# Small tables on the ScalarE queue, a new order of the last two pairs, filler matmuls, states in reading order, and fp32 replication in a fused vision-tower kernel

## What was changed

The eight small tables are issued by ScalarE instead of SyncE. The first fold runs over the input chunks in the outer loop and keeps six accumulators in three banks; w3 comes in three contiguous parts, and the Abs, Exp and Ln of lambda stand behind its six copies. The last pair's values and keys change places with those of the pair before in the queue and on TensorE, and the own projection and the mix of the last group are moved. Matmuls whose product is not used (`keep_busy`, 128 columns, bf16) are added before the parts of the last two pairs' keys and behind seven steps of the last group. The step size is computed in two halves in two banks; the split into bf16 parts and the stacking go, and the replication is an fp32 matmul over 32 rows. `y_buf` is written with the token innermost, so that rows leave in the order (image, token), and the store and a permuted identity put them back. The batches of tiles are 2, 2, 4, 4, 4, 4, 2, 2 instead of 2, 4, 4, 4, 4, 4, 2.

```diff
+BUSY_PAIR = 30
+BUSY_BURST = 14
+BUSY_BEHIND = {"mix": 10, "attn_turn": 6, "project": 38, "token_turn": 6, "step_size": 8, "output": 36, "quant_turn": 4}
-        starts = [0, *range(SCAN_TILES // 2, NT, SCAN_TILES), NT]
+        starts = [0, SCAN_TILES // 2, *range(SCAN_TILES, NT, SCAN_TILES), NT - SCAN_TILES // 2, NT]
-    hooks += [["token_turn"], ["step_size", "split"]] + wait + [["stack"]]
+    hooks += [["token_turn"], ["step_size", "split"]] + 2 * wait
...
+    last = ends[final]
+    order.append(("own", 0, last))
+    for part in range(3):
+        order.append(("v", part, final - 1))
+        if part == 1:
+            order.append(("place", 0, final - 1))
+        hook()
+    order.append(("copy_v", 0, final - 1))
+    order.append(("copy_own", 0, last))
+    order.append(("mix", 0, last))
+    hook()
+    order.append(("kq", 0, final))
+    hook()
+    order.append(("mix", 1, last))
+    order.append(("kq", 1, final))
+    order.append(("copy_kq", 0, final))
+    order.append(("v", 0, final))
+    order.append(("turn", 0, final))
+    order.append(("v", 1, final))
+    order.append(("score", 0, final))
+    order.append(("v", 2, final))
+    order.append(("copy_v", 0, final))
+    order.append(("place", 0, final))
+    order.append(("mix", 2, last))
...
-            for i in range(2):
-                cols = slice(i * KT // 2 * 128, (i + 1) * KT // 2 * 128)
-                sp.dma_start(w3t[:, :, cols], a["w3t"][:, :, cols]).then_inc(w3_loaded[i], 16)
-            for dst, src in small:
-                sp.dma_start(dst, src).then_inc(small_loaded, 16)
+            for i in range(3):
+                chunks = slice(2 * i, 2 * i + 2)
+                sp.dma_start(w3t[:, chunks, :], a["w3t"][:, chunks, :]).then_inc(w3_loaded[i], 16)
...
+                if n == NPAIR - 1:
+                    load_values(n - 1)
+                if n < NPAIR:
+                    if n == RING - 1:
+                        sp.wait_ge(fold_ps, KT)
+                    elif n >= RING:
+                        sp.wait_ge(kq_done, n - RING + 1)
+                    for i in range(2):
+                        at = ((n % RING) * 3 + i) * PIECE
+                        sp.dma_start(ring[:, at:at + PIECE], a["wkq"][n, i]).then_inc(kq_loaded[n % RING][i], 16)
+                if n not in (0, RING, NPAIR - 1):
+                    load_values(n - 1)
...
+            def first_fold():
+                for j in range(KT):
+                    if j % 2 == 0:
+                        pe.wait_ge(w3_loaded[j // 2], 16)
+                    for i in range(KT):
+                        last = mm(ps_w[i // 2][:, i % 2 * D:(i % 2 + 1) * D], w3t[:, j, i * 128:(i + 1) * 128], w4[:, j, :],
+                                  j == 0 and i % 2 == 0, j == KT - 1)
...
+            def keep_busy(bank, count):
+                for _ in range(count):
+                    mm(bank[:, BANK - 128:BANK], identb[:, :], identb[:, :], False, False)
...
                 if part < 2:
+                    if n >= BUSY_PAIR:
+                        keep_busy(ps_kq, BUSY_BURST)
                     pe.wait_ge(kq_loaded[n % RING][part], 16 * (n // RING + 1))
...
-                return [ps_w[1][0:DH, h * g.M:(h + 1) * g.M] for h in range(2)]
+                return [bank[0:DH, 0:g.M] for bank in STEP_BANKS]
...
-                    pe.wait_ge(stacked, 3 * (g.g + 1))
+                    pe.wait_ge(delta_ready, 2 * g.g + 1)
+                elif g.batches[i][0] == NT // 2:
+                    pe.wait_ge(delta_ready, 2 * g.g + 2)
...
-                    last = mm(ps_w[i % 3][:, cols], stack_spread[:, q, :], d_stack[:, at:at + g.M], True, True)
+                    rows = slice(QUAD * third, QUAD * (third + 1))
+                    last = mm(ps_w[i % 3][:, cols], spread[rows, q, :], delta[rows, h * g.M:(h + 1) * g.M], True, True)
...
-                    mm(ps_o[0:g.M, 0:D], ident[0:g.M, 0:g.M], resid[0:g.M, :], True, False)
+                    mm(ps_o[0:g.M, 0:D], by_row[:, :], resid[0:g.M, :], True, False)
...
+                if n is GROUPS[-1] and step in BUSY_BEHIND and not (step == "mix" and i < 2) and not (step == "output" and i < n.nb - 1):
+                    keep_busy(ps_kq, BUSY_BEHIND[step])
...
+            for dst, src in small:
+                act.dma_start(dst, src).then_inc(small_loaded, 16)
...
-                act.dma_start(out[OWN * n.t0:OWN * n.t0 + n.M, :], o_sb[0:n.M, :]).then_inc(stored, 16)
+                act.dma_start(out[OWN * n.t0:OWN * n.t0 + n.M, :].rearrange("(t b) d -> b t d", b=OWN),
+                              o_sb[0:n.M, :]).then_inc(stored, 16)
...
-                v.tensor_tensor(y_buf[:, j0 * g.M:j1 * g.M].rearrange("p (j t b) -> p j b t", t=g.T, b=OWN),
+                v.tensor_tensor(y_buf[:, j0 * g.M:j1 * g.M].rearrange("p (j b t) -> p j b t", t=g.T, b=OWN),
                                 in_tiles(segments(h_buf, g, j0, j1)[:, :, 1:]), c,
                                 ALU.mult).wait_op(scanned, g.b0 + i + 1, "sem-ge").then_inc(y_ready, 1)
```

More of the change, by code:

```diff
@@ L45 @@
 SCAN_LAG = 2
+BUSY_PAIR = 30
+BUSY_BURST = 14
+BUSY_BEHIND = {"mix": 10, "attn_turn": 6, "project": 38, "token_turn": 6, "step_size": 8, "output": 36, "quant_turn": 4}
 SCAN_TILES = BANK // (max(GROUP_PAIRS) * 2 * OWN)
-assert sum(GROUP_PAIRS) == NPAIR and max(GROUP_PAIRS) * 2 * OWN <= 128 and not any(n % 2 for n in GROUP_PAIRS)
+assert SCAN_TILES == QUAD // CT and set(GROUP_PAIRS) == {8} and sum(GROUP_PAIRS) == NPAIR and max(GROUP_PAIRS) * 2 * OWN <= 128 and not any(n % 2 for n in GROUP_PAIRS)
 class Group:
@@ L101, in schedule, with hook @@
     ends = {g.last: g for g in GROUPS if g.np}
-    for n in range(NPAIR + 1):
+    final = NPAIR - 1
+    def hook():
+        if waiting:
+            order.extend(waiting.pop(0))
+    for n in range(final):
         if n == CLASS_AT:
@@ L105, in schedule @@
         for part in range(3):
-            if n < NPAIR:
-                order.append(("kq", part, n))
-            if part == 0 and n + 1 in ends:
+            order.append(("kq", part, n))
+            if part == 0 and n + 1 in ends and n + 1 < final:
                 order.append(("own", 0, ends[n + 1]))
@@ L113, in schedule @@
                 order.append(("mix", 0, ends[n - 1]))
-            if part == 2 and n < NPAIR:
+            if part == 2:
                 order.append(("copy_kq", 0, n))
-                if n + 1 in ends:
+                if n + 1 in ends and n + 1 < final:
                     order.append(("copy_own", 0, ends[n + 1]))
-            if waiting and n < NPAIR:
-                order += waiting.pop(0)
+            hook()
         for part in range(3):
@@ L122, in schedule @@
                 order.append(("v", part, n - 1))
-            if part == 0 and n < NPAIR:
+            if part == 0:
                 order.append(("turn", 0, n))
@@ L126, in schedule @@
                 order.append(("copy_v", 0, n - 1))
-            if part == 1 and n < NPAIR:
+            if part == 1:
                 order.append(("score", 0, n))
             if part == 2 and n - 1 in ends:
[L130 to L135, removed]
+                order += [("mix", 1, ends[n - 1]), ("mix", 2, ends[n - 1])]
+                waiting += group_hooks(ends[n - 1])
+            hook()
[3 more added lines that the diff above has]
+        order.append(("v", part, final - 1))
+        if part == 1:
+            order.append(("place", 0, final - 1))
[3 more added lines that the diff above has]
+    order.append(("mix", 0, last))
+    hook()
+    order.append(("kq", 0, final))
+    hook()
+    order.append(("mix", 1, last))
[9 more added lines that the diff above has]
+    order.append(("mix", 2, last))
+    for hook in waiting + group_hooks(last):
         order += hook
@@ L284, in vit_tower @@
             sem(s) for s in ("w4_loaded", "w2_loaded", "w1_loaded", "w0_loaded", "p1_loaded", "wout_loaded"))
-        w3_loaded = [sem(f"w3_loaded{i}") for i in range(2)]
+        w3_loaded = [sem(f"w3_loaded{i}") for i in range(3)]
         kq_loaded, v_loaded = ([[sem(f"{name}{s}{i}") for i in range(2)] for s in range(RING)] for name in ("kq_loaded", "v_loaded"))
@@ L307, in vit_tower @@
                              "dexp_ready", "dln_ready"))
-        delta_ready, part0_ready, rest_ready, part1_ready, parts_ready = (
-            sem(s) for s in ("delta_ready", "part0_ready", "rest_ready", "part1_ready", "parts_ready"))
-        stacked, part_sum, joined = (sem(s) for s in ("stacked", "part_sum", "joined"))
+        delta_ready, part_sum, joined = (sem(s) for s in ("delta_ready", "part_sum", "joined"))
         rep_ps, input_ready, decay_ready, carry_ready, scanned, y_ready, y_used = (
@@ L339, in _, with load_values @@
         def _(sp):
-            sp.dma_start(w4, a["w4"]).then_inc(w4_loaded, 16)
-            for i in range(2):
-                cols = slice(i * KT // 2 * 128, (i + 1) * KT // 2 * 128)
```

(111 more changed lines are left out.)

35 lines of the change are left out of this document (20 added, 15 removed).

## The program it belongs to

```python
# tokenizer: 64 patches n, batch b = 64 images, 768 inputs each, 192 outputs
q, k, v = (einsum('bnf,nfd->bnd', flat, W) + b  for W in Wq, Wk, Wv)     # a weight per patch
scores  = einsum('bnd,cnd->nbc', q, k) / sqrt(192)                       # images against images
attn    = einsum('nbc,cnd->bnd', softmax(scores), v)
att     = layernorm(attn) * ln_g + ln_b + flat @ p1_w + p1_b
h       = (((att@w0+b0)@w1+b1)@w2+b2)@w3+b3)@w4+b4 + att@p2_w + p2_b      # no nonlinearity between
tokens  = concat(cls, softmax(h, axis=2))                                # 65 tokens of 192
# selective scan over the tokens, 192 channels x 16 states
x       = layernorm(tokens)
delta   = softplus(x @ Wd.T + bd);  B = x @ WB.T;  C = x @ WC.T
h_t     = exp(-delta_t*lam) * h_{t-1} + delta_t*B_t;   y_t = h_t * C_t
tokens += y.reshape(.., 192*16) @ Wout.T + bout
out     = tokens + (int8(layernorm(tokens)/0.02) @ weight_t) * EFF + bias
```

## Baseline

| item | value |
|---|---|
| median of runs | 482.1 us |
| profiled execution | 481.98 us |
| its span (slowest core, 5) | 480.1 us; the cores 476.7 to 480.1 |
| PE, DVE, ACT busy | 82%, 30%, 22% of the span |
| HBM read | 138.12 MB |
| 16 to 20 us | DMA share 1.02, 186 GB/s |
| 40 to 60 us | DMA share 1.00, 331 GB/s |
| 428 to 430 us | DMA share 0.50, PE clock 0.50 |
| 432 to 434 us | DMA share 0.03, PE clock 0.50 |
| 450 to 460 us | DMA share 0.00, PE clock 0.50, PE busy 5.79 us, DVE 7.00 us |
| 460 to 470 us | DMA share 0.01, PE clock 0.91, PE busy 7.14 us, DVE 9.96 us |

### Profiler output for the unedited kernel

The page is one execution under the profiler, slowest core; times in us unless marked ns, Lnnn a source line. Parts: engine busy times, 40 slices in busy tenths (PEclk is TensorE's granted clock), DMA queues, the critical chain, the costliest instruction groups (busy, mean ns, idle before and its releaser), DMA issues.

```text
span 480.1 us, 10924 instructions; the slowest of 8 cores (476.7 to 480.1 us)
## 1 busy us (share of the span) xinstructions
PE 391.5 (82%) x4520; PEld 293.1 (61%) x4520; DVE 142.2 (30%) x383; ACT 104.9 (22%) x356; POOL 26.0 (5%) x94
## 2 busy tenths in 40 slices
PE   0699999798875979997759699997596999968473
PEld 0699977575644656865546477775454777745462
DVE  3000011132200318920102159311012594102395
ACT  1011111143110126311101164111011540201450
POOL 0000010000100010000000200000002000000100
PEclk9899999799987989998969789999697899969578
DMA  6999999999999999999999999999999999970000
GB/s 196 264 317 335 316 328 324 331 335 321 331 336 330 331 333 331 336 329 319 336 329 331 334 334 324 341 330 317 339 342 331 325 336 321 333 240 4 1 1 8
DMA packets 25030, 139.22 MB, mean 290 GB/s; under 512 B 2883, under 2 KB 5718, under 8 KB 16406
## 3 DMA queue, kind: packets, MB, share of 16 engines
q1 hardware_dynamic: 24390, 138.13, 87.6%
q10 hardware_dynamic: 592, 0.40, 0.3%
HBM read 138.12 MB, written 0.40 MB: 288 GB/s over the span
## 4 chain that ended last, share of the span: by engine, by line
PE 38%; DMA 29%; SPq 22%; DVE 4%; ACT 3%; issue 3%; POOL 1%; POOLq 0%; ACTq 0%; DVEq 0%
DMA ring<-in_wkq 27%; PE ps_w L386 13%; PE ps_kq L386 10%; SPq L368 8%; PE ps_o L386 7%; SPq L374 6%; PE ps_v L386 5%; SPq L357 4%; SPq L380 3%; DMA bffn_bc<-in_bffn 3%; ACT d_stack L757 2%; PE ps_att L386 1%; DVE work L979 1%; DVE work L969 1%; SPq L345 1%
## 5 line engine op out<-in xcount | busy, mean ns | idle before, releaser
L386 PE MATMUL ps_kq<-ring,xring 128*8 128x96 f32 (+1 forms) x2304 | 132.7, 307 | 49.4 <-DMA ring<-in_wkq 49.1
L386 PEld LDWEIGHTS ps_kq<-ring,xring 128*8 128x8 f32 (+1 forms) x2304 | 96.8, 117 | 72.5 <-issue 65.0
L386 PE MATMUL ps_v<-ring,xring 128*64 128x192 f32 x768 | 84.9, 344 | 0.0
L873 DVE TENSOR_TENSOR kT_sb<-ps_att,p 96x256 f32<-96x256 f32 x32 | 13.4, 420 | 179.9 <-PE ps_att L490 179.9
L386 PEld LDWEIGHTS ps_v<-ring,xring 128*64 128x64 f32 x768 | 47.5, 139 | 20.8 <-issue 13.3
L386 PE MATMUL ps_o<-wout,work 128*128 128x192 f32 (+1 forms) x240 | 42.2, 340 | 3.5 <-DVE work L979 3.5
L767 ACT ACTIVATE work<-ps_w,neglam 128x128 f32<-128x128 f32 (+1 forms) x120 | 32.5, 349 | 30.0 <-DVE work L961 29.9
L386 PEld LDWEIGHTS ps_o<-wout,work 128*128 128x128 f32 (+1 forms) x240 | 32.4, 173 | 7.4 <-DVE work L979 4.8
L969 DVE TENSOR_TENSOR_SCAN work<-work 128x544 f32<-128x544 f32 (+3 forms) x35 | 32.9, 939 | 0.0
L719 ACT ACTIVATE probT<-ps_att 128x16 f32<-128x16 f32 x32 | 5.9, 186 | 116.9 <-PE ps_att L386 116.9
L386 PE MATMUL ps_w<-ring 128*128 128x192 f32 x72 | 15.3, 382 | 15.9 <-DMA ring<-in_w3t 11.6
(11 more groups left out here) (145 smaller groups left out, 326.7 us busy)
## 6 DMA issues: line engine op xcount, KB each, us to landing
ring<-in_wkq SPq DMA_DIRECT2D x64, 1152.0 KB, 27.5
ring<-in_wv SPq DMA_DIRECT2D x64, 576.0 KB, 27.7
xring<-in_x SPq DMA_DIRECT2D x16, 768.0 KB, 28.4
ring<-in_w3t SPq DMA_DIRECT2D x2, 1152.0 KB, 11.8
work<-in_w2t SPq DMA_DIRECT2D x1, 2304.0 KB, 18.1
wout<-in_w1t SPq DMA_DIRECT2D x1, 2304.0 KB, 24.1
wout<-in_wout SPq DMA_DIRECT2D x1, 2304.0 KB, 14.4
ring<-in_w SPq DMA_DIRECT2D x1, 576.0 KB, 4.8
```

The costliest lines, as they stand in the source:

```text
L386: return nc.tensor.matmul(o, l, r, start=start, stop=stop, skip_group_check=True)
L873: v.tensor_tensor(kT_sb[:, :, :, :].rearrange("p h e c -> p (h e) c"), ps_att[0:DH, 0:256].rearrange("p (i c) -> p i c", c=NB), bk[:, n, : ...
```

## A guess before measuring

It took the DMA stream to bound the kernel up to about 431 us, then the last group's chain of some 49 us. Gains of 2 + 5 + 3.2 + 1.5 + 2 + 1 = 14.7 us gave 467.4 us, range 461.5 to 473.5.

## On the chip

The kernel now needs 0.67% more time.

The changed kernel takes 486.8 us (median of 8 runs, 484.12 to 489.71) where the kernel before takes 482.81 (8 runs). The ratio is 1.0067 with an interval of 1.0036 to 1.0097: it is slower by 0.4 to 1.0%. In some executions the cores of one die ran at a lower clock and took longer, and times and ratios leave them out: two of the ten of the run with the fp32 replication alone, two of the five with 96 rows and no bursts, and one of the kernel before.

The account below looks back on a forecast made before the run.

Parts of the forecast that it names:

- a clock that stays at half in the last scan: Last scan: with fp32 replication at clock 0.50, TensorE passes DVE as bottleneck and takes back 5 us or more; unsummed.
- The last mix 5 us earlier after the last landing: Kernel's tail: pair 30's values no longer behind the last keys on TensorE; mix ends about 5 us earlier after last landing.
- the stream's end 2 us earlier: End of the DMA stream: longer packets and a fuller queue bring it forward by about 2 us.
- The idle time that the prediction read in the stream, 44 us of 280: Stream, 120 to 400 us: TensorE idle 44 us, so a ring stall by the added replication was thought unlikely.
- The rival at 486 us: Stream and tail: 14 us of added replication all exposed, filler delays last chain, tail gives only 10; slower given 0.04.
- Stack and step size, 4.7 us: Before the first replication: split and stack go, about 3.2 us; halved step size and faster clock bring about 1.5.
- Reading with the token innermost, some 2 us: Last scan on DVE: 0.67 instead of 1.07 us a batch of four, some 2.5 us over six, less one extra batch.
- The last projection and what follows it at a full clock, 1 us: Kernel's end: the last projection of 2.23 us and the matmuls behind it gain about 1 us at full clock.

## Afterwards

### Why the prediction was wrong

The prediction was 467.4 us, faster by 15; the kernel is slower by 4. It named the way in which this could happen, a clock that stays at half in the last scan and takes back 5 us or more, but put it outside the sum. Two of its steps failed: the last scan, forecast 2 us shorter and 5.9 us longer on the slowest core of the traced execution, and the end of the last group's attention, forecast 7 us earlier and 1.7 us later (median of its cores).

**Main cause.** In the last group's scan TensorE became the limit on most cores, at half clock. The step size is now copied over the 16 states ("replicated") by fp32 matmuls, two of 32 rows for each of 24 tiles. At a granted clock of 0.50 these take 10.1 us beside 13.8 us of output projections, and the scan takes 24.2 us on the slowest core, where it took 18.3 before. On the three cores where the clock stayed at 1.00 it takes 17.2. With the same replication run over 96 rows, zeros in two thirds of its matrix, the clock was back within about 3 us of the first replication on every core and the kernel took 480.1 us, a ratio of 0.9943 (0.992 to 0.9966) against 1.0067; with the bf16 replication put back it took 480.01.

**The step that failed first: the clock in the last scan.** The sum let the clock be faster ahead of the scan and full at the last projection, and put nothing for a clock at half in between, without a reason. On core 6, the slowest, the clock fell at 448 us while TensorE had gaps between the steps ahead of the scan (4.30 us busy of 5, fillers among them) and stayed at 0.50 for 20 us while it was busy 5.00 of 5; it came back at 472 us, after the last replication had ended at 467.68, when projections alone were left. On one more core it came back behind the replication too, on the other three in its last microsecond. What decided which cores lost the clock no run shows: core 0 was busy only 4.13 us in the same 5 us and kept it. The 96-row run shows that the rows in use made the difference in getting it back; how the chip measures them no run shows. The Trainium skill, in "TensorE: Matmul & The Clock Gate", Part 1, says that the throttled clock is the default and that activity releases it. The two levels are those of the rows here, but a TensorE that counts as busy all the time did not release it. The Trainium skill has it on the same page, in "Why this matters for your kernels", that a matmul over 32 rows takes as long as one over 128. The trace agrees as far as it goes: between 120 and 400 us, 144 replication matmuls over 32 rows took 22.3 us, and 144 over 96 rows 22.1 us.

**The last mix 5 us earlier after the last landing, and the stream's end 2 us earlier.** The second half was right in size: the bytes left after 420 us fell from 2.98 to 2.06 MB, 2.8 us at 331 GB/s; which part of the change did it no run shows. The first half failed: `attn`, the operation behind the last group's last mix, came at 440.7 instead of 439.0 us. The values of pair 30 and the first mix, from behind the last keys, and the group's own projection, from between the keys of pair 30, were put right in front of the last keys, where TensorE had waited 3.8 us. There they take 7.2 us on core 6, from 422.43 to 429.62, with 1.0 us in which the mix waits for the copy of the own projection, and the bursts come on top. And TensorE came there late: in the kernel before the chain of waits still stands on a transfer until 427.92 us, in the changed one on every core for the last time at 364 to 367 us, and behind it on TensorE. So it came to the last keys only at 429.6 us on core 6, after they had landed. The bursts before the keys, put in as filler, are on the path:

```profile
430.68 0.96 PE L420 MATMUL ps_kq<-identb 128*128 128x128 bf16 x14
...
433.63 0.95 PE L420 MATMUL ps_kq<-identb 128*128 128x128 bf16 x14
```

These are two of the four, in the timeline of core 0 of the changed kernel (start us, us), with TensorE busy right before and behind. Without the four bursts alone `attn` came 3.7 us earlier and the kernel took 482.17 us, a ratio of 0.9991 (0.9971 to 1.0012). With both the 96 rows and no bursts the ratio was 0.9867 (0.9805 to 0.9928), as much as the two losses together. Even then `attn` came at 437.5 us, 1.5 us earlier than before and not 7, and on seven of eight cores TensorE still did not wait for the last keys. The idle time that the prediction read in the stream, 44 us of 280, was real, but it lies all along the stream; there were only 3.8 us of it in front of the last keys, where the moved work went.

**The rival at 486 us.** The prediction's strongest way to a slower kernel gave 486 us, near the 486.8 measured, by luck. Its 14 us of added replication were right (22.3 instead of 7.6 us between 120 and 400 us), and filler did delay the last chain. But the replication did not stall the stream, which ran at a DMA share of 1.00 and 332 GB/s against 331: TensorE's idle time before the keys took most of it up, 31.3 instead of 41.4 us. What it cost is the late `attn` and the last scan.

**Stack and step size, 4.7 us.** Right in kind, too large: from `attn` to the first replication it is 3 us less. With the stack gone the first half of delta, the step size, is ready early, but TensorE is not: on core 6 delta starts at 448.6 us and takes 0.29, and the second half of the step size, the projections to B and C and 8 fillers (0.85 us) stand ahead of the replication until 451.25 us. The stack had hidden them.

**Reading with the token innermost, some 2 us.** The size of the operation was right, 678 instead of 1067 ns, and reading the states in the whole scan fell from 6.5 to 4.4 us on VectorE. The scan on a core at full clock is only 1.1 us shorter, 17.2 instead of 18.3 us: with four small batches instead of two, the products of the step size with B take 4.4 instead of 4.1 us and the scan operations 8.1 instead of 7.7.

**The last projection and what follows it at a full clock, 1 us.** It brought 0.1 to 0.4. On core 5 of the kernel before the clock was already 1.00 from 465 to 475 us, where the last projection stands, so there was little to gain; from the last read to the statistics it was 1.1 us and is 1.0 on a core at full clock, and from there to the last operation 4.4 and 4.1.

**What was not in the sum.** From the last operation's start to the end of the span it is 3.2 us instead of 2.4 (479.42 to 482.6, and 477.74 to 480.1). The store with permuted rows lies there; it was not tried alone, but the slowest cores of all the runs with it show 3.1 to 3.3 us there, and that of the kernel before with the fp32 replication alone, without it, 2.4.

**What stays open.** 476.4 us with both losses gone is still 9 us above the prediction. Some 5 to 6 of it are the `attn` that does not come earlier: with the bf16 replication put back and the bursts kept, `attn` came at 436.9, so the longer replication costs there too; both taken away at once was not tried.

### What to carry to other kernels

Before moving work ahead of a wait, add up the work and compare it with the idle time at that very place; filler that finds no idle time is work on the path. When a change makes TensorE's share of a stage about as long as VectorE's, cost that stage at both levels of the granted clock, and take the slowest core, since one core at half clock sets the time. Work that the idle time of a stream takes up on average can still arrive late at its end: follow the chain of waits there. In this kernel the replication over 32 rows was padded with zero rows to 96 at no cost that showed, and that brought the clock back.

### What the runs showed of the hardware

With TensorE busy 5.00 of 5 us in four stretches running, the granted clock of the slowest core stayed at 0.50 through the fp32 replication over 32 rows; with the same number of matmuls over 96 rows it was at 0.67 in the first such stretch and at 0.99 in the second. The time of these matmuls between 120 and 400 us was the same with 32 and with 96 rows, 22.3 and 22.1 us for 144.

Which core was the slowest changed from run to run, and its span with it: 482.6 to 488.2 us in the eight runs of the changed kernel. In the one that was traced, five of the eight cores lost the clock in the last scan.

The small tables landed later from ScalarE's queue, with the last at 28.05 us instead of 20.31, while the layers' folding still went on earlier (the second product began at 29.42 instead of 31.88 us).
